# First stage of a fused graph network kernel: GpSimd's roots ahead of its gathers, and the look-up's index made by ScalarE and GpSimd

### What is the reference?

```python
xn = _layernorm(x, axis=-1)                    # (x - mean) / sqrt(var + 1e-5), 6250 x 256
h_neigh = xn @ W_neigh                         # 256 x 256
_, idx = jax.lax.top_k(h_neigh, 32)            # the 32 largest of each row stay
h_sparse = h_neigh * mask(idx)
...
summed = jax.ops.segment_sum(h_sparse[src], dst, num_segments=n)
```

### What was edited?

ScalarE now makes half of (count + C - 2), cut at zero, with one Relu activation of 128 x 2 elements into `lookf`. GpSimd converts it to the integer index `lidx` with a copy, and issues the gathers. VectorE's two instructions for this are gone, and two waits in its look-up are loosened by one instruction (`link` waits for the instruction just issued, `near` for the one before it). GpSimd's body g now makes the roots of pair g + 1 and then the look-up of pair g - 1 (before: of pair g), so the roots of a pair stand ahead of the gathers. The gathers of pair g wait until VectorE has evaluated those of pair g - 1, as before.

```diff
--- before.py
+++ after.py
@@ -215,6 +215,7 @@
         nrow = sb("nrow", [1, 2, CT * P], I32)
         lidx = sb("lidx", [P, 2], I32)
         lookf = sb("lookf", [P, 2])
+        halfway = sb("halfway", [P, 1])
         tidx = sb("tidx", [P, 4], I32)
         half = sb("half", [P, 16])
         headmask = sb("headmask", [P, P])
@@ -390,6 +391,7 @@
         zeroed = sem("zeroed")
         lk, lk_ps, lk_ok, lk_st, lk_in, turned_ps, turned_sb = (
             sem(n) for n in ("lk", "lk_ps", "lk_ok", "lk_st", "lk_in", "turned_ps", "turned_sb"))
+        place_ok, place_in = sem("place_ok"), sem("place_in")
         xT_in = [sem(f"xT_in{j}") for j in range(TRIO)]
         x_in = [sem(f"x_in{j}") for j in range(TRIO)]
         r1_st = [sem(f"r1_st{j}") for j in range(TRIO)]
@@ -518,7 +520,7 @@
         NLOAD = 16 * len(loads)
         ZPART = ZFILL // 5
         assert 5 * ZPART == ZFILL
-        N_CONST = 16
+        N_CONST = 17
 
         block = ctx.enter_context(nc.Block())
 
@@ -955,12 +957,13 @@
             nc.gpsimd.affine_select(out=padneg[:, :], in_=padneg[:, :], compare_op=ALU.is_ge, fill=NEG,
                                     base=N - 1, pattern=[[-P, NT]], channel_multiplier=-1).then_inc(consts, 1)
             nc.gpsimd.memset(half[:, :], -0.5).then_inc(consts, 1)
+            nc.gpsimd.memset(halfway[:, :], 0.5 * (C - 2)).then_inc(consts, 1)
             nc.gpsimd.memset(ones[:, :], 1.0).then_inc(consts, 1)
             nc.gpsimd.memset(zrow[:, :], 0.0).then_inc(consts, 1)
             nc.gpsimd.memset(mem_v[:, HID:HID + 1], 1.0).then_inc(consts, 1)
             nc.gpsimd.memset(none[:, :], 0.0).then_inc(consts, 1)
             nc.gpsimd.memset(group8[:, :], 1.0).then_inc(consts, 1)
-            po.wait_ge(consts, 15)
+            po.wait_ge(consts, 16)
             g8 = group8[:, :].rearrange("p (a b) -> p a b", b=8)
             nc.gpsimd.affine_select(out=g8, in_=g8, compare_op=ALU.is_ge, fill=0.0,
                                     base=0, pattern=[[-8, P // 8], [0, 8]], channel_multiplier=1
@@ -985,7 +988,12 @@
 
             def look_up(g):
 
-                po.wait_ge(lk_ok, 2 * g + 1)
+                po.wait_ge(place_ok, g + 1)
+                if not (isinstance(g, int) and g == 0):
+                    po.wait_ge(lk_ok, g)
+                po.nop(nofuse=True)
+                nc.gpsimd.tensor_copy(lidx[:, :], lookf[:, :]).then_inc(place_in, 1)
+                po.wait_ge(place_in, g + 1)
                 po.nop(nofuse=True)
                 for s in range(2):
                     nc.gpsimd.indirect_dma_start(
@@ -1000,10 +1008,16 @@
                     for i in (4, 5):
                         nc.gpsimd.tensor_tensor(moe[:, i, :], moe[:, i, :], half[:, 0:2 * EX],
                                                 ALU.pow).then_inc(moe_root, 1)
-                look_up(g)
+                if not (isinstance(g, int) and g == 0):
+                    look_up(g - 1)
             first_roots(0)
+            body(0)
             po.wait_ge(lk_st, 32)
-            ahead_groups(po, NG, body)
+            body(1)
+            with po.Fori(2, NG - 1) as g:
+                body(g)
+            body(NG - 1, True)
+            look_up(NG - 1)
             phase_end(po, 1)
 
             def gather_pass(table_, i0, ring):
@@ -1745,6 +1759,11 @@
                     fn(sign_junk, firsts, ACT.Sign, bias=nid[:, 1, bass.ds(t, 1)], scale=-1.0,
                        accum_out=look[:, 1, bass.ds(t, 1)]).then_inc(act_step, 1)
                     act.wait_ge(act_step, t + 1)
+                if not (isinstance(g, int) and g == 0):
+                    act.wait_ge(place_in, g)
+                act.nop(nofuse=True)
+                fn(lookf[:, :], look[:, 1, bass.ds(2 * g, 2)], ACT.Relu, bias=halfway[:, 0:1],
+                   scale=0.5).then_inc(place_ok, 1)
             tokens_out(0)
             ahead_groups(act, NG, body)
             for i in range(2 * CT):
@@ -2107,16 +2126,9 @@
                 for s in range(2):
                     near(stt(match[:, s, :], found[:, s, 1:P], nid[:, 0, bass.ds(2 * p + s, 1)],
                              found[:, s, P + 1:2 * P], ALU.is_equal, ALU.mult), True)
-                link(nc.vector.tensor_copy(look[:, 3, tiles], found[:, :, P]))
-                link(red(look[:, 2, tiles], match, AX.X, ALU.max))
+                near(nc.vector.tensor_copy(look[:, 3, tiles], found[:, :, P]), True)
+                near(red(look[:, 2, tiles], match, AX.X, ALU.max), True)
                 tt(look[:, 5, tiles], found[:, :, 0], nid[:, 0, tiles], ALU.is_equal).then_inc(lk_ok, 1)
-                v.wait_ge(lk_ok, 2 * p + 2)
-
-            def chunks_of(p):
-
-                v.wait_ge(act_step, 2 * p + 2)
-                link(ts(lookf[:, :], look[:, 1, bass.ds(2 * p, 2)], C - 2.0, 0.0, ALU.add, ALU.max))
-                ts(lidx[:, :], lookf[:, :], 0.5, None, ALU.mult).then_inc(lk_ok, 1)
 
             def body(g, last_pair=False):
                 if not last_pair:
@@ -2139,7 +2151,6 @@
                     stt(nbuf(s, 1280, D), wk[s], NEG, h[s], ALU.is_equal, ALU.mult).then_inc(sg["hs_ok"], 1)
                 if not (isinstance(g, int) and g == 0):
                     look_up(g - 1)
-                chunks_of(g)
             front(0)
             tokens(0)
 
```

### What did one profiled run look like?

How to read it: one execution, slowest core, us unless ns; L and a number is a source line. 1 busy time by engine, 2 the same in 40 slices (tenths; PEclk the granted TensorE clock), 3 DMA queues, 4 the chain that set the end, 5 groups by cost and what they waited for, 6 DMA issues and landing times. The chain is left out here.

```text
span 6676.8 us, 108759 instructions
## 1 busy us (share of the span) xinstructions
PE 5326.5 (80%) x22641; PEld 4073.6 (61%) x22641; DVE 3194.5 (48%) x10797; ACT 2690.9 (40%) x7088; POOL 3670.5 (55%) x4192
## 2 busy tenths in 40 slices
PE   3477777765666659867999999999896799999999
PEld 2244444443444448735676677666674688888888
DVE  8832222211111124466777777666664444444443
ACT  3433333332332322213555555555554244444443
POOL 2377777777777733257777777777773111111110
PEclk6688888888887879979999999999998899999999
DMA  6444444455555533375555555555554211111110
GB/s 141 144 123 124 126 125 124 126 133 138 138 138 138 137 95 106 90 228 137 148 149 146 146 145 145 139 139 139 138 140 78 81 31 31 31 31 29 31 31 6
DMA packets 489451, 744.67 MB, mean 112 GB/s; under 512 B 117334, under 2 KB 372046, under 8 KB 488105
## 3 DMA queue, kind: packets, MB, share of 16 engines
q0 software_dynamic: 171232, 467.42, 26.0%
q1 hardware_dynamic: 310570, 266.73, 16.6%
q10 hardware_dynamic: 7200, 6.56, 0.3%
HBM read 593.23 MB, written 147.19 MB: 111 GB/s over the span
## 5 line engine op out<-in xcount | busy, mean ns | idle before, releaser
L1017 POOL DMA_INDIRECT reg<-t_xn,sidx x1632 | 1545.6, 947 | 516.4 <-issue 473.1
L1208 PE MATMUL psB<-reg 128*128 128x257 f32 x4896 | 1550.1, 411 | 349.9 <-DMA reg<-t_hs,sidx 289.7
L1017 POOL DMA_INDIRECT reg<-t_hs,sidx x1632 | 1548.4, 949 | 502.9 <-issue 477.3
L1208 PEld LDWEIGHTS psB<-reg 128*128 128x128 f32 x4896 | 898.6, 200 | 641.9 <-issue 288.2
L1467 PE MATMUL psA<-reg,fold 128*128 128x257 f32 x3264 | 1010.0, 391 | 133.0 <-DVE nb L2528 122.8
L2194 DVE TENSOR_TENSOR reg<-psT,slot_c 128x1024 f32<-128x1024 f32 x204 | 249.8, 1224 | 1581.0 <-PE psB L1208 1580.6
L2528 DVE SCALAR_TENSOR_TENSOR nb<-psA,reg 128x257 f32<-128x257 f32 x1632 | 666.2, 421 | 502.1 <-DMA reg<-t_xn,sidx 254.7
L1926 ACT COPY reg<-psB 128x257 f32<-128x257 f32 x1630 | 604.1, 371 | 743.5 <-PE psB L1208 713.7
L1208 PE MATMUL psA<-reg 128*128 128x257 f32 x1632 | 567.5, 466 | 395.0 <-DMA reg<-t_hs,sidx 382.5
L1467 PEld LDWEIGHTS psA<-reg,fold 128*128 128x128 f32 x3264 | 592.5, 191 | 326.1 <-DVE nb L2528 224.3
L1666 PE MATMUL psB<-reg 128*128 128x256 f32 x3200 | 732.0, 380 | 2.2 <-ACT reg L1996 2.2
(11 more groups left out here) (440 smaller groups left out, 6676.5 us busy)
## 6 DMA issues: line engine op xcount, KB each, us to landing
t_sum<-reg SPq DMA_DIRECT2D x408, 128.5 KB
reg<-t_qk SPq DMA_DIRECT2D x1632, 16.1 KB
reg<-t_hs,sidx POOLq DMA_INDIRECT x1632
reg<-t_xn,sidx POOLq DMA_INDIRECT x1632
nb<-in_x SPq DMA_DIRECT2D x100, 128.0 KB
nb<-t_xnT SPq DMA_DIRECT2D x100, 128.0 KB
nb<-t_xn2T SPq DMA_DIRECT2D x100, 128.0 KB
t_sum<-zrow SPq DMA_DIRECT2D x5, 1285.0 KB
```

What stands on the lines that cost most here:

```text
L1017: nc.gpsimd.indirect_dma_start(out=GR[:, slot, 0:D], out_offset=None, in_=table_[:, :], in_offset=bass.IndirectOffsetOnAxis(ap=sidx[:, h, ...
L1208: return mm(psums[:, 0:D1], SEL[:, s, :], GR[:, ring_slot, :], start=True, stop=True)
```

### How long did it take before?

| what | value |
|---|---|
| time, median of 3 runs | 6680.97 us (6676.18 to 6682.86) |
| the profiled execution's own time | 6678.57 us |
| span of the profile | 6676.8 us |
| first stage, from the start to the first instruction of the next one on VectorE | 0 to 327.7 us |
| VectorE busy from 150 to 250 us | 87.07 us of 100 |
| ScalarE, TensorE, GpSimd busy there | 41.85, 42.84, 26.75 us |
| granted TensorE clock there | 0.59 |
| DMA busy there | 0.60 |
| statistics of a pair begin on VectorE | 206.32, then 217.96 us |
| the look-up's first VectorE instruction (L2108) of the pair between | 215.46 us |

### What was predicted before the run?

VectorE was taken to set the first stage's pace. Saving 30 us over 24 pairs, less 8 for the gathers and 6 at the stage's end, gave 16 us less, 6665 us, range 6646 to 6682.

### Faster or slower?

The kernel now needs 0.54% less time.

The changed kernel takes 6646.98 us in the median (6643.95 to 6649.43, 4 runs) against 6680.27 us before in the same set: a ratio of 0.9946, 95% interval 0.9934 to 0.9958, or 33 us less. The first stage accounts for it: VectorE's first instruction of the next stage starts at 294.86 us instead of 327.72, 32.9 us earlier.

What follows compares the result with a forecast made beforehand.

Steps and rivals of the forecast that it cites:

- The bound: First stage's loop over tile pairs: VectorE sets the pace at 11.65 us, idling only 0.42 us (loop's turn) and 0.46 us (roots).
- the saving of a pair: First stage's loop: VectorE's shorter work and the vanished wait for roots save 1.26 us a pair, 30 us over 24 pairs.
- Wait for the roots, 0.46 us a pair: VectorE's wait for GpSimd's roots, behind two gathers, goes once the roots stand ahead of the gathers: 0.46 us a pair.
- Two index instructions with the wait ahead of them 0.5 us, and two drains 0.3 us: VectorE's look-up: two instructions and their waits removed, about 0.5 us a pair; copy and reduction starting without drain, some 0.3.
- The gathers behind the roots, 8 us lost: Gathers ready at about 8.6 us, VectorE asks at 8.7; pairs with loads or fills wait, averaging 0.35 us, 8 us total.
- The fear for them: Strongest way to slower: loop gathers land 2 us later throughout, costing 48 us against 24 gained, about 6705 us; slower 0.05.
- The stage's end, 6 us lost: First stage's end: two powers, last two look-ups' gathers and VectorE's work between them stand in one row, costing 6 us.
- ScalarE's activation costs nothing: First stage's loop: ScalarE's extra small activation fits in its idle time.

### Why the prediction had the direction and missed the size

The main cause of the gain is that VectorE, which sets the pace of the first stage, needs 10.11 us for a pair of tiles instead of 11.65, over 24 pairs 37 us. Of the 1.54 us, 0.71 come from the roots standing ahead of the gathers, and 0.83 from the two index instructions and the three waits taken off VectorE. The stage's end gives 4.6 us back, and the stage is 32.9 us shorter. The kernel went from 6680.27 to 6646.98 us, 33 us. The prediction said 16 us.

**The bound.** It said that VectorE sets the pace and has two idle places in a pair, one of them 0.46 us for the roots. Right: what was taken from VectorE's row and not given back as a wait shortened the pair, and nothing else came to bound the loop.

**Which terms missed.** The prediction's sum was 24 pairs at 1.26 us, 30 us, less 8 us for the gathers and 6 us at the end. The profile has 1.54 us a pair, 37 us, less 0.9 and 4.6 us. So two terms missed by about 7 us each, the loss to the gathers and the saving of a pair, and all of the misses lie on the same side.

**Wait for the roots, 0.46 us a pair: too small, 0.71 us in the changed kernel.** This is the miss in the saving of a pair. With GpSimd's order changed alone the pair fell by 0.67 us, and the stage by 17.4 us. The idle time in the row is only what VectorE stood still. A wait also keeps its instruction from overlapping the one in front (0.09 us: it now starts before the end of that one), and the root of the second tile came later than that of the first, so that the normalising of two tiles took 0.89 us instead of 0.73. The changed kernel's timeline shows both: the normalising starts 0.54 us sooner after the statistics, and the MAX8 behind it another 0.17 us sooner, 0.71 us in all.

**Two index instructions with the wait ahead of them 0.5 us, and two drains 0.3 us: right.** (A drain is here the wait for the instruction just issued, ahead of the next.) The stretch from the look-up's copy to the next statistics fell by 0.83 us. A kernel with the three waits put back, and nothing else, took 0.50 us more a pair, and 0.52 us more in this stretch: 0.28 us at the two drains and 0.24 us at the wait for the last comparison. The two instructions themselves are the other 0.31 us.

**The gathers behind the roots, 8 us lost: this is the step that failed.** The prediction held that the gathers, issued behind the roots, would be ready after 8.6 us where VectorE asks after 8.7, and that loads and zero fills would then make VectorE wait 0.35 us a pair. VectorE waited 0.9 us for them in the whole loop ahead of its end. Of the 15 pairs in which a load of weights or tables or a zero fill was issued, 1.9 to 3.3 us behind the second gather, three show a wait: 0.43, 0.20 and 0.29 us. So a load or fill in the pair was not enough to make VectorE wait; the 0.35 us had no row behind it.

That little was to spare was right, but by luck. From the start of the statistics in a pair of the changed kernel, roots are done at 2.29 us, the first gather's issue begins at 3.19, the second's at 4.52, and VectorE asks at 8.44. The time to landing in the profile counts from the beginning of the issue: in a kernel in which the gathers were made about 1.2 us later, one landed after 6.3 us and VectorE, waiting, started 6.50 us after the issue began. The prediction counted the second issue's 0.95 us in "two gathers 2.3 us" and then the landing behind it, so it had that time twice. (Its own terms, 2.4 + 1 + 2.3 + 2.8, add up to 8.5 and not 8.6.) Against this it took a landing of 2.8 us, and in the changed kernel the gathers take longer:

```profile
reg<-t_chunk,lidx POOLq DMA_INDIRECT x34, 3.3
```

That is the median from 100 to 280 us; the usual second gather is ready for VectorE 3.5 us after its issue begins, and VectorE asks 3.92 us after it, so about 0.4 us are to spare. The longer landing goes with other transfers close behind the gather (a store 0.06 us behind it and a load of `in_x` 0.97, where in the kernel before it was 3.47 and 4.37); that they cause it was not tested.

Nor did the gathers come newly into the pair that uses them. Before, they stood in the same pair, the second issued 7.49 us ahead of VectorE's look-up; the change left them 3.92 us. The fear for them was sound: with both gathers made about 1.2 us later and nothing else changed, the kernel lost all of the gain in the median (ratio 1.0000, 0.9990 to 1.0009), with 25.0 us of waits for the gathers, up to 3.7 us in one pair.

**The stage's end, 6 us lost: right in kind, 4.6 us.** The two powers of 5.83 us on GpSimd, the gathers of the last pair but one, VectorE's look-up and the gathers of the last pair stand in one row. VectorE waits 4.98 and 6.62 us there, before 6.44 us once.

**ScalarE's activation costs nothing: right.** It takes 0.29 us, in time in which ScalarE was idle.

Put right, the sum is 24 x 1.54 - 0.9 - 4.6 = 31.5 us, against 32.9 by the traces; the remaining 1.4 us lie in the first pairs. From the second statistics to the sixth it was 53.62 us before and 46.03 after, 7.6 us less, where four times 1.54 is 6.2; VectorE waits there for loads and stores in both kernels, and this was not followed further.

**In the steady pairs the parts are worth more together than apart.** The index moved off VectorE, with GpSimd's old order, saved only 0.47 of its 0.83 us a pair: VectorE comes round sooner, but the gathers start when it has ended, and the roots wait behind them. Its wait grew from 0.46 to 0.82 us. The order alone saved 0.67 us, together they save 1.54.

The Trainium skill, "VectorE: DVE Perf Modes", section "The DRAIN you can't avoid", says that a semaphore after each of eight copies costs nothing beyond the flush that stands between them anyway. Here the three waits between small VectorE instructions and at the loop's turn cost 0.50 us a pair by a run; for this case the measurement decides.

### What carries over to other kernels?

Where an engine with two duties serves the one that sets the pace, put the duty with the short deadline first, and give the other the slack that is left. Reckon both anew when VectorE gets faster: with it relieved alone, 0.36 of the 0.83 us came back as a longer wait for the roots. Price a removed wait by the distance between the instructions on both sides of it, not by its idle time. A chain that moves under the loop's own period should be added up from starts to starts, and how much room it has can be measured by making it later: here about 0.4 us were left, and 1.2 us of delay took the whole gain back.

### What did the runs show of the hardware that was not expected?

- A gather of 128 rows of 1 KB, with an issue of 0.95 us, was ready for VectorE 3.1 to 3.2 us after its issue began in the kernel with the gathers 1.2 us later, in pairs with no load of weights and no zero fill. There it took 3.58 us with a zero fill of 1285 KB issued 0.73 us behind it, 4.84 us with two loads of 512 KB, the first 0.73 us behind it, and 6.50 us with two loads of 1024 KB 0.74 us behind it. In the changed kernel, with the loads 1.92 us behind the gather, it took 4.21 us beside the loads of 512 KB and at most 3.91 us beside those of 1024 KB.
- Two waits for the instruction just issued, between small VectorE instructions, and one at the loop's turn cost 0.50 us a pair together. Two index instructions of 0.17 us each made up only the other 0.31 us of the same stretch.
- GpSimd's copy of 128 x 2 elements from float to integer takes 0.17 us, where a power of 128 x 1 takes 0.55; the first gather's issue begins 0.76 us after it.
